# Softmax attention inside a transformer block: the inverse of the denominators in eight pieces of 64 columns instead of four of 128

## The diff under test

The plan gives VectorE one inverse of 64 columns behind each of the scores 1 to 7 of the pair in which ScalarE copies the denominators, and the eighth behind score 0 of the next pair. Before, inverses of 128 columns stood behind scores 1, 3 and 5 of that pair and behind score 1 of the next. ScalarE's copies stay behind score 1 and the product of GpSimd behind score 5 of the next pair. GpSimd now waits for eight inverses of a block instead of four.

```diff
 TAKES = HG * TQ * NQ * (NQ + 1) // 2 + NQ
 LEAD = 74
+SHARES = 8
...
-                if behind and r == 1:
-                    if before[1] == 0 and (p > 1 or not first):
-                        plan += {0: [("finish", ended), ("invert", ended, 0)], 1: [("invert", ended, 1)], 2: [("invert", ended, 2)]}.get(j, [])
+                if behind:
+                    if before[1] == 0 and (p > 1 or not first) and u:
+                        plan += [("finish", ended)] if u == 1 else []
+                        plan.append(("invert", ended, u - 1))
                     elif before[1] == 1 and (ended >= 0 or not first):
-                        plan += {0: [("invert", ended, HG - 1)], 2: [("store", ended)]}.get(j, [])
+                        plan += {0: [("invert", ended, SHARES - 1)], 5: [("store", ended)]}.get(u, [])
                 u += 1
...
     if last:
-        plan += [("finish", NQ - 1)] + [("invert", NQ - 1, c) for c in range(HG)] + [("store", NQ - 1)]
+        plan += [("finish", NQ - 1)] + [("invert", NQ - 1, c) for c in range(SHARES)] + [("store", NQ - 1)]
...
-                            reach(pool, inv_ready, n, NQ, q + 1, HG)
+                            reach(pool, inv_ready, n, NQ, q + 1, SHARES)
...
-                            cols = slice(item[2] * P, (item[2] + 1) * P)
+                            cols = slice(item[2] * QB // SHARES, (item[2] + 1) * QB // SHARES)
```

## What the kernel has to compute

```python
def _L0_ffn_ref(x, Wq, Wk, Wv, Wo, w_ln1, w_ln2, Wr, Wg, Wu, Wd):   # HID 512, 16 heads of 32, 8 experts, INTER 1024
    ...
    attn = jnp.einsum('bqhd,bkhd->bhqk', q, k) * scale
    causal = jnp.tril(jnp.ones((s, s), bool))
    attn = jnp.where(causal[None, None], attn, -jnp.inf)
    attn = jax.nn.softmax(attn, axis=-1)
    h = jnp.einsum('bhqk,bkhd->bqhd', attn, v).reshape(b, s, hid)
    x = residual + h @ Wo.T
    residual = x
    xn = _rmsnorm(x, w_ln2)
    moe_out = _moe(xn.reshape(-1, hid), Wr, Wg, Wu, Wd).reshape(b, s, hid)
    return residual + moe_out
x = L0_attn_x                                   # (1, 2048, 512), float32
x = _layernorm(x + _L0_attn_ref(x, ...), axis=-1)   # linear attention with decay
x = _layernorm(x + _L0_ffn_ref(x, ...), axis=-1)
```

## Where the time went without the edit

| | |
|---|---|
| time, median of 3 runs | 1906.92 us (1897.48 to 1908.54) |
| the profiled execution | 1901.05 us, span 1899.3 us |
| PE (matmul) busy | 1728.3 us (91%) |
| DVE busy | 985.1 us (52%) |
| ACT busy | 739.4 us (39%) |
| POOL busy | 719.7 us (38%) |
| softmax attention, 505 to 1075 us: PE / DVE / ACT / POOL busy | 536.11 / 387.79 / 317.69 / 381.17 us of 570 |
| granted TensorE clock in that stretch | 0.98 |

### Profiler output for the unedited kernel

The page is one execution under the profiler, slowest core; times in us unless marked ns, Lnnn a source line. Parts: engine busy times, 40 slices in busy tenths (PEclk is TensorE's granted clock), DMA queues, the critical chain, the costliest instruction groups (busy, mean ns, idle before and its releaser), DMA issues. The chain is left out here.

```text
span 1899.3 us, 30818 instructions
## 1 busy us (share of the span) xinstructions
PE 1728.3 (91%) x10258; PEld 1249.5 (66%) x10260; DVE 985.1 (52%) x2148; ACT 739.4 (39%) x1378; POOL 719.7 (38%) x782
## 2 busy tenths in 40 slices
PE   6999996998899999999999685899999999999991
PEld 5888885997444544444443364687887877878780
DVE  5666565223777687686782287324244144141414
ACT  3222323331345555555566343324234144141411
POOL 2512222232355767677677465122212122121210
PEclk9999997999789999999999898899999999999996
DMA  6111112666112222123122184425252452424215
GB/s 223 51 50 47 37 46 86 215 202 187 38 52 52 55 68 74 40 74 75 35 74 72 59 226 124 156 34 161 35 164 61 138 161 38 160 46 153 34 28 188
DMA packets 126917, 181.24 MB, mean 95 GB/s; under 512 B 30714, under 2 KB 64250, under 8 KB 126682
## 3 DMA queue, kind: packets, MB, share of 16 engines
q1 hardware_dynamic: 86944, 100.30, 17.5%
q10 hardware_dynamic: 23994, 53.52, 8.0%
q0 software_dynamic: 15888, 26.31, 7.5%
HBM read 127.97 MB, written 52.09 MB: 95 GB/s over the span
## 5 line engine op out<-in xcount | busy, mean ns | idle before, releaser
L1358 ACT ACTIVATE sa_probs<-sa_psS 128x512 f32<-128x512 f32 (+3 forms) x640 | 310.5, 541 | 267.1 <-PE sa_psS L1311 127.8
L1401 POOL TENSOR_TENSOR sa_pair_sum<-sa_probs 128x512 f32<-128x512 f32 (+2 forms) x320 | 336.0, 1063 | 97.2 <-ACT sa_probs L1358 86.0
L1288 PE MATMUL sa_psM<-stack_k,stack_q 96*128 96x512 f32 (+3 forms) x640 | 275.6, 446 | 19.1 <-DVE sa_piece_max L1437 9.4
L1437 DVE TENSOR_REDUCE sa_piece_max<-sa_psM 128x1 f32<-128x512 f32 x384 | 248.7, 680 | 78.7 <-PE sa_psM L1288 77.7
L1307 PE MATMUL sa_psS<-stack_q,stack_k 97*128 97x512 f32 (+3 forms) x640 | 242.2, 387 | 9.3 <-ACT sa_probs L1358 4.1
L1288 PEld LDWEIGHTS sa_psM<-stack_k,stack_q 96*128 96x128 f32 x640 | 126.5, 201 | 124.6 <-DVE sa_piece_max L1437 54.3
L2207 DVE TENSOR_TENSOR ex_inner<-ex_gate,ex_psU 128x512 f32<-128x512 f32 x72 | 49.2, 687 | 218.6 <-PE ex_psU L215 216.3
L2006 POOL DMA_INDIRECT ex_share<-shares_dram,ex_done_ids x35 | 34.7, 991 | 314.3 <-DMA ex_done_ids<-ids_dram 306.9
L1307 PEld LDWEIGHTS sa_psS<-stack_q,stack_k 97*128 97x128 f32 x640 | 124.6, 195 | 37.7 <-ACT sa_probs L1358 16.4
L1433 DVE CUSTOM_DVE_ANT_0 sa_masked<-sa_psM,mask 128x128 bf16<-128x128 f32 (+3 forms) x256 | 120.9, 481 | 45.1 <-PE sa_psM L1288 42.3
L2211 DVE TENSOR_TENSOR ex_innerT_lo<-ex_psT,ex_innerT_hi 128x512 fp32r<-128x512 f32 x72 | 46.3, 685 | 187.7 <-ACT ex_innerT_hi L2131 187.5
(11 more groups left out here) (257 smaller groups left out, 3523.5 us busy)
## 6 DMA issues: line engine op xcount, KB each, us to landing
raw_g<-L_ffn_WgT_in ACTq DMA_DIRECT2D x7, 2048.0 KB
raw_u<-L_ffn_WuT_in ACTq DMA_DIRECT2D x7, 2048.0 KB
raw_d<-L_ffn_WdT_in ACTq DMA_DIRECT2D x7, 2048.0 KB
stack_k<-k_hi_dram SPq DMA_DIRECT2D x48, 128.0 KB
stack_q<-q_hi_dram SPq DMA_DIRECT2D x96, 64.0 KB
la_x<-L_attn_x_in SPq DMA_DIRECT2D x16, 256.0 KB, 2.8
la_x_res<-L_attn_x_in SPq DMA_DIRECT2D x16, 256.0 KB, 2.8
x_dram<-la_x SPq DMA_DIRECT2D x16, 256.0 KB, 2.0
```

Source lines behind the costliest of these rows:

```text
L1288: ins = nc.tensor.matmul(bank[:, 0:width], q_st[own][j][0:R, tile * P:(tile + 1) * P], k_st[own][j][0:R, p * QB:p * QB + width], start=Tru ...
L1358: nc.scalar.activation(probs[i % 2][j][:, r, first:QB], psS[u % NB][:, first:QB], ACT.Exp, scale=SCALE).then_inc(probs_ready, 1)
L1401: nc.gpsimd.tensor_tensor(pair_sum[i % 2][j][:, both:QB], probs[i % 2][j][:, 0, both:QB], probs[i % 2][j][:, 1, both:QB], ALU.add).then_in ...
L1437: nc.vector.reduce_max(piece_max[:, j, t, p:p + 1], psM[at % TAKES % NB][:, 0:width], AX_X).then_inc(max_taken, 1)
```

## A guess before measuring

It took TensorE, busy 536 of 570 us, to bound softmax attention. Fourteen block ends at 0.6 us made 8 us, less 1 us: plus 7 us, and 0.1 us for the last block; it gave 1913 us, range 1900 to 1924.

## On the chip

Run time went up by 1.1%.

The changed kernel takes 1925.94 us (median of 4, 1924.08 to 1929.33) against 1907.73 us (1897.48 to 1910.81) for the kernel before: the ratio is 1.011, 95% interval 1.0079 to 1.0141. It is slower by 1.1%, some 18 us, and lies above the range of the prediction. The profiled execution took 1924.57 us with a span of 1922.8 us.

A forecast was written before the change was run, and what follows sets the result against it.

The forecast's parts named there:

- Where the cost arises: Eight takes behind a block end: four pieces, 1.9 us instead of 0.94, come ahead of the maximum freeing the last take's bank.
- The size of the holds: Behind block ends in softmax attention: later last takes and values cost 8 us, less 1 us, so plus 7 us.
- fourteen block ends at 0.6 us each: Fourteen of sixteen block ends have takes beside them; VectorE has slack at narrow masked ones, so 0.6 us each, 8 us.
- the block for which it gave 1.0 us: The block end in the stretch shown: last take (710.99) and values (711.66) should both begin about 1.0 us later.
- the 1 us taken off for shorter single holds: In softmax attention, shorter single holds of the maxima by inverses were to give back 1 us of the 8 us.
- The added terms, 7 and 0.1 us: Plus 7 us for fourteen block ends after the deduction, and 0.1 us for the last block's pieces.
- the bound of what spreading could win: TensorE's waits for maxima over the whole stretch, 8.8 and 1.9 us, so spreading the inverses could win at most 11 us.
- The price of a piece: Each halved inverse on VectorE should take near 0.48 us, 0.95 us for two.
- the 0.1 us of the sum: Behind the last block, eight pieces take 0.1 us more than four, from a little fixed cost.
- TensorE's clock was taken as fixed: The forecast for softmax attention counted only waits and VectorE time; it had no term for TensorE's clock.

## Review

### Why the prediction missed

The main cause of the slower kernel is the place of the inverses. At the end of each block of 512 queries VectorE inverts that block's denominators, in pieces between its other work. VectorE also reads raw scores out of three PSUM banks (a take is TensorE's matmul into such a bank, a maximum is VectorE's reduction that frees it again). With more inverse time ahead of one of these maxima TensorE is held, which means that it waits for a free bank. This has two prices: 8 to 9 us in which TensorE is held directly, and 13 to 15 us because TensorE then runs at half its clock for short stretches, called falls here. The lower figures are from medians over all executions, the higher ones from one trace of each kernel. Lost clock time is (1 - granted clock) summed over the time. The prediction had the first price and not the second, and gave a slowdown of over 1% a chance of 0.06.

**Where the cost arises: right.** It said that the sum of VectorE's work does not matter but its place does: behind a block end TensorE does eight takes before it multiplies the values, and what VectorE does ahead of the maximum of the fifth decides when TensorE can begin the last. With four pieces of 64 columns there instead of one of 128, the eighth take would come later. The runs bear this out from both sides. With 64-column pieces put back in pairs at the old places the kernel took 1905.62 us (ratio to before 1.0014, 0.9995 to 1.0033). With the old 128-column inverses, and only the last of each block moved ahead of that maximum, it took 1925.48 us (1.0129), as much as the changed kernel. With small pieces and none of them ahead of that maximum it took 1896.08 us (0.9958).

**The size of the holds: nearly right.** The sum had fourteen block ends at 0.6 us each, which it took as 8 us, less 1 us. Fourteen ends it was: there the values came 0.28 to 1.24 us later behind ScalarE's copy, 0.72 us on average (a few of them with the clock already fallen), and in the block for which it gave 1.0 us they came 0.80 us later. Without the lost clock time the stage of softmax attention grew by 8.8 us, from 544.7 to 553.5 us, and the whole program by some 8 us in medians over all executions. Whether the 1 us taken off for shorter single holds was there cannot be told from these. The added terms, 7 and 0.1 us, make 1914 us from 1906.92, not the 1913 us that it gave. The prediction also took 11 us, the matmuls' waits for the maxima, as the bound of what spreading could win. With small pieces and none ahead of that maximum these waits fell from 10.7 to 3.5 us and the kernel won 7.7 us, within the bound; but the bound leaves out the lost clock time, 10.2 us in this stage before the change.

**The price of a piece: slightly low.** It took 0.48 us for a piece; the median is 541 ns, so four take 2.2 us, not 1.9. By their starts, though, the maximum behind a piece begins 0.45 to 0.46 us after it, as the next instruction overlaps its end. VectorE's busy time over the stage did not change (377.42 and 377.56 us). Behind the last block, where the inverses stand in a row, four old ones take 3.39 us and eight new ones 3.43 us, so the split adds 0.04 us there and not the 0.1 us of the sum. The Trainium skill, "VectorE: DVE Perf Modes", in its section on the TRN2 errata, says that instructions reading SBUF pay a fixed latency each, so that many small ones pay it many times. The durations agree with it, 2 x 541 - 948 = 134 ns for a split, but the rows in a row show next to nothing of it, and it did not reach the end of the kernel.

**The step that failed: TensorE's clock was taken as fixed.** The sum has no term for the clock, which leaves it at the 0.98 that the stage had before; the prediction gives no reason for that. With the 13 us of the medians added, its 1913 us would have been 1926 us, near the 1925.94 us measured. The trace after shows 12 stretches at half clock, 1.2 instead of 2.4 GHz, where the one before had 4. Nine of the twelve begin 7 to 10 us behind a block end's copies, in takes where VectorE is busy almost without a gap and TensorE is not. A fall costs 1.7 us or 3.4 us; in all the lost clock time of the stage went from 10.2 to 25.6 us. In medians over all executions that of the whole program went from 82 to 95 us. That this comes from the holds was shown by giving TensorE work in them: with four superfluous multiplications ahead of the held takes of each block end, the changed kernel had 3 falls, lost 6.8 us and took 1913.78 us instead of 1925.94, although these 60 matmuls by themselves made the stage 2.6 us longer. The same work in the kernel before took away the three falls that stood behind its block ends; three others, late in the stage, came. The kernel with one large inverse of each block moved ahead has the same lost clock time as the changed one, 25.6 us, with half as many inverses; it follows the holds, not the pieces. The Trainium skill, "TensorE: Matmul & The Clock Gate", section "A second HAM failure mode: psum-queue depth-cycling", tells of a kernel that goes round PSUM banks, in which TensorE idles so often for a short while that its clock swings between half and full. The trace agrees: in the 4 us ahead of each of the nine falls stand two or three waits at the three banks, 0.1 to 0.6 us each, and TensorE was busy 1.18 to 1.79 us of the last 2 us.

The sign of this could be read ahead. In the kernel before, three of the four falls of this stretch stood 8 to 9 us behind a block end, the last of them at 892 us, 2.3 us behind a wait of TensorE of 0.60 us for a maximum:

```profile
889.77 0.33 PE L1288 MATMUL sa_psM<-stack_k,stack_q 96*128 96x128 f32 x1 [0.60 <-DVE sa_piece_max L1437]
```

A mean of 0.98 over 570 us, 10 us of lost time, hid that it was made of four falls, three of them at the place the change was about to touch.

**What stays open.** The clock does not fall in every held stretch. In the trace of the changed kernel fourteen block ends are held longer than before, and nine had a fall; what sets these apart was not found. With small pieces and no falls 7 to 10 us behind block ends, the kernel still lost 10.3 us in five falls at other places, three of them late in the stage, where TensorE waited for other things (0.84 us for the negated maxima, 0.56 and 0.30 us for ScalarE). The places and counts of the falls are those of one trace for each kernel. The kernel before lost between 72 and 94 us of clock time from one execution to another, so most of its scatter in time, 1897 to 1912 us, may be clock too. How short a hold may be before it costs clock was not measured, nor what 128-column inverses would do with none of them ahead of that maximum, so the 7.7 us won with small pieces are not shown to need small pieces.

### What to carry to other kernels

Before side work is put on an engine that empties a ring of buffers for a saturated TensorE, count what stands ahead of the buffer release that the last matmul before the next long phase waits for; here work moved behind that point no longer held TensorE where it mattered. Cutting the side work into smaller pieces changed nothing by itself: the same 64-column pieces gave 1896, 1906 or 1926 us by their places alone. Where TensorE is near its bound, look for the places where the granted clock already falls; a change that adds short holds there pays more than the holds, here 13 us of clock on 8 us of waiting in medians over all executions.

### What the hardware showed that was not expected

- Waits of TensorE of 0.1 to 0.6 us, two or three in 4 us, were followed by stretches at half clock, at a loss of 1.7 or 3.4 us each. In the 2 us before them TensorE was busy 59 to 90% of the time.
- Superfluous work on the bottleneck engine made the kernel faster: with 60 more matmuls the changed kernel took 1913.78 instead of 1925.94 us, and its lost clock time fell from 95 to 80 us.
- An inverse of 64 columns takes 541 ns against 948 ns for 128, but the next instruction starts 0.45 us after it, and eight of 64 in a row take 3.43 us against 3.39 us for four of 128; the fixed part is mostly hidden under the next instruction.
